# Attention scores from 32-row tiles of TensorE, with the groups overlapped

## The diff under test

The stacks go. After the rotation, each 128-row tile of q or k is transposed as a whole (four transposes for 16 heads), and its high and low parts are kept in `turned`: four heads lie in the four 32-row quarters of the partitions. The three products of a head are three matmuls of 32 rows, and the four heads of a group are issued one after another, each into a bank of its own. The causal mask of S is added by four matmuls of 32 rows in bf16, and the maximum of four heads is one VectorE instruction over four banks. The negated maximum is added to S^T by a fourth 32-row product. One exponential covers four banks. S of group g and S^T of group g-1 alternate on the same four banks ("fills"), with expert, sum and value matmuls between them. The projections of v use other banks, the transposes of x move to the end of the sequence before, and gate and up weights are loaded by quarter.

```diff
-                def stack(g):
-                    for h in range(GH):
-                        for j in range(2):
...
-                            for t in range(NT):
-                                last = nc.tensor.transpose(b[0:SPLIT, t * P:(t + 1) * P],
-                                                           parts[:, j, t, h].bitcast(F32), ident[:])
...
-                def scores(g, part):
...
-                            last = nc.tensor.matmul(b[:, col:col + width], stacks[0][0:SPLIT, h, t * P:(t + 1) * P],
-                                                    stacks[1][0:SPLIT, h, 0:width], start=True, stop=True)
+        S_FILLS = ((3,), (2, 0), (1,))
+        T_FILLS = ((0,), (1, 3), (2,))
...
+                def turn(n):
+                    t, j = TILES[n]
+                    b = acquire("turn", n)
+                    pe.wait_ge(qk_ready, START + 2 * NT * i + n + 1)
+                    for g in range(NG):
+                        last = nc.tensor.transpose(b[:, g * P:(g + 1) * P], qk[:, n % 2, g * P:(g + 1) * P], ident[:])
+                    last.then_inc(ring_full, 1)
+
+                def scores(g, fill):
+
+                    for s, value in quad_released(i, "s", g, fill):
+                        pe.wait_ge(s, value)
+                    banks = [bank_of("s", g, fill, h) for h in range(GH)]
...
+                    for t, col, width in s_blocks(fill):
+                        for a, c in ((0, 0), (0, 1), (1, 0)):
+                            for h, b in enumerate(banks):
+                                d = slice(HD * h, HD * (h + 1))
+                                nc.tensor.matmul(b[:, col:col + width], turned[a][d, 0, g, t * P:(t + 1) * P],
+                                                 turned[c][d, 1, g, 0:width], start=(a + c == 0), stop=False,
+                                                 skip_group_check=True)
+                        for j in range(4):
+                            for h, b in enumerate(banks):
+                                d = slice(HD * h, HD * (h + 1))
+                                last = nc.tensor.matmul(b[:, col + width - P:col + width], causal_parts[d, 0, j],
+                                                        causal_parts[d, 1, j], start=False, stop=(j == 3),
+                                                        skip_group_check=True)
+                    last.then_inc(ring_full, 1)
+
+                def scores_t(g, fill):
...
+                    for t, col, width in t_blocks(fill):
+                        for a, c in ((0, 0), (0, 1), (1, 0)):
+                            for h, b in enumerate(banks):
+                                d = slice(HD * h, HD * (h + 1))
+                                nc.tensor.matmul(b[:, col:col + width], turned[a][d, 1, g, t * P:(t + 1) * P],
+                                                 turned[c][d, 0, g, S - width:S], start=(a + c == 0), stop=False)
+                        for h, b in enumerate(banks):
+                            d = slice(HD * h, HD * (h + 1))
+                            last = nc.tensor.matmul(b[:, col:col + width], ones_r[d, :],
+                                                    shift_rows[d, S - width:S], start=False, stop=True)
+                    last.then_inc(ring_full, 1)
...
+                def exps(g, fill):
+                    act.wait_ge(*full(i, "t", g, fill, GH - 1))
...
+                    nc.scalar.activation(prob[:, :, to:to + width], ring[:, :, 0:width], ACT.Exp, scale=SCALE)\
+                        .then_inc(exp_done, 1)
...
-                            last = nc.vector.tensor_tensor_reduce(
-                                out=part, in0=part, in1=mask[:, S - width:S], scale=1.0, scalar=-3e38,
-                                op0=ALU.add, op1=ALU.max, accum_out=peak[:, t, 2 * pair + hh:2 * pair + hh + 1])
+                def peaks(g, fill):
+
+                    if fill == 0:
+                        dve.wait_ge(shift_lo, START + NG * i + g)
+                    dve.wait_ge(*full(i, "s", g, fill, GH - 1))
+                    for t, col, width in s_blocks(fill):
+                        nc.vector.tensor_reduce(peak[:, t], ring[:, :, col:col + width], AX_X, ALU.max)\
+                            .then_inc(s_read, 1)
...
+                for g in range(NG + 1):
+                    pair = g and (g < PAIRS or more)
+                    next_pair = g < NG and (g + 1 < PAIRS or more)
+                    if g < NG:
+                        scores(g, 0)
+                    if g == 0:
+                        project_v(2)
+                    else:
+                        shifts(g - 1)
+                        if g >= 2:
+                            values(g - 2, (0,))
+                        if pair:
+                            expert_gate_up(i, g, range(3, KC))
+                        if g >= 2:
+                            sums(g - 2, (0,))
+                        scores_t(g - 1, 0)
+                        if g == 1:
+                            project_v(3)
+                        else:
+                            values(g - 2, REST)
+                            sums(g - 2, REST)
+                        if pair:
+                            expert_turn(i, g)
+                    if g < NG:
+                        scores(g, 1)
+                        if g:
+                            expert_down(g)
                     if g:
+                        scores_t(g - 1, 1)
                     if next_pair:
                         expert_rows(i, g + 1)
+                        expert_gate_up(i, g + 1, range(1))
+                    if g < NG:
+                        scores(g, 2)
                     if next_pair:
+                        expert_gate_up(i, g + 1, range(1, 2))
+                    if g:
+                        scores_t(g - 1, 2)
+                    if next_pair:
+                        expert_gate_up(i, g + 1, range(2, 3))
```

More of the change, by code:

```diff
@@ L610, in bank @@
             return ctx.enter_context(nc.psum_tensor(name, [P, 512], F32))
-        ring = [bank(f"ring{j}") for j in range(4)]
+        ring = ctx.enter_context(nc.psum_tensor("ring", [P, 4, 512], F32))
         o_bank, sum_bank = bank("o_bank"), bank("sum_bank")
@@ L661, in stage_two @@
         wo_ready = count("wo_ready")
-        gu_in, dn_in = count("gu_in"), count("dn_in")
+        gu_in, dn_in = [count(f"gu_in{k}") for k in range(KC)], count("dn_in")
         xe_in, xeT_full, xeT_ready = sem("xe_in"), count("xeT_full"), count("xeT_ready")
@@ L666, in stage_two @@
         now_set, added = count("now_set"), sem("added")
[L670 to L696, removed]
@@ new lines, in stage_two, with s_blocks, t_blocks, v_use @@
+        T_FILLS = ((0,), (1, 3), (2,))
+        FILLS = len(S_FILLS)
+        def s_blocks(fill):
+            col = 0
+            for t in S_FILLS[fill]:
+                yield t, col, P * (t + 1)
+                col += P * (t + 1)
+        def t_blocks(fill):
+            col = 0
+            for t in T_FILLS[fill]:
+                yield t, col, P * (NT - t)
+                col += P * (NT - t)
+        TILES = [(t, j) for j in range(2) for t in range(NT)]
+        PAD = ((), None, 0)
+        def v_use(t):
+            return [(("v", t), v_ready, t + 1)]
@@ new lines, in qk_use, with turn_use, s_through, s_uses @@
+        def qk_use(n):
+            return [(("qk", n), rope_read, n + 1)]
+        def turn_use(n):
+            return [(("turn", n), turn_ready, n + 1)]
+        def s_through(fill):
+            return sum(len(tiles) for tiles in S_FILLS[:fill + 1])
+        def s_uses(g, fill):
+            return [(("s", g, fill, h), s_read, NT * g + s_through(fill)) for h in range(GH)]
+        def t_uses(g, fill):
+            return [(("t", g, fill, h), exp_done, FILLS * g + fill + 1) for h in range(GH)]
@@ L711, in stage_two @@
+        uses = qk_use(0)
+        for n in range(1, len(TILES)):
+            uses += qk_use(n) + turn_use(n - 1)
+        uses += v_use(0) + turn_use(len(TILES) - 1) + 3 * [PAD]
+        for g in range(NG + 1):
+            for fill in range(FILLS):
+                uses += (s_uses(g, fill) if g < NG else []) + (t_uses(g - 1, fill) if g else [])
         uses += [(("wo", t), wo_ready, t + 1) for t in range(NT)]
@@ L713, in stage_two, with quad_released, v_bank @@
         number = {name: m for m, (name, _, _) in enumerate(uses)}
-        assert RING_N % 4 == 0
-        each = {xo_lo: KC, rope_read: 2 * NT, v_ready: NT, q_ready: NH, k_ready: NH, s_read: S_N * NG,
-                shift_in[1]: 2 * NG, exp_done: EXPS * 2 * NG, wo_ready: NT}
+        ring_count = {name: sum(1 for u in uses[:m + 1] if u is not PAD and (u[0][0] not in "st" or u[0][-1] == GH - 1))
+                      for name, m in number.items()}
+        FULLS = ring_count["wo", NT - 1]
+        assert RING_N % 4 == 0 and number["s", 0, 0, 0] % 4 == 0 and number["wo", 0] % 4 == 0
```

(317 more changed lines are left out.)

309 lines of the change are left out of this document (109 added, 200 removed).

## The program it belongs to

```python
x = hidden_states                                   # (8, 512, 512)
xn = layernorm(x)
q, k, v = proj(xn, Wq), proj(xn, Wk), proj(xn, Wv)  # 16 heads x 32
q, k = rope(q), rope(k)
scores = einsum('bhqd,bhkd->bhqk', q, k) / sqrt(32)
scores = where(causal, -inf, scores)
out = einsum('bhqk,bhkd->bhqd', softmax(scores), v) @ Wo.T
# FFN on the first CAP = 64 assignments of each expert:
g = silu(x_ec @ w_gate); u = x_ec @ w_up; y = (g * u) @ w_down
result = x + out + scatter_add(y * weight) + shared_expert(xn)
```

## The kernel as it stood

| | |
|---|---|
| Time, median of 3 (lowest to highest) | 1504.95 us (1503.51 to 1505.48) |
| Profiled execution, its time and its span | 1501.36 us, 1499.7 us |
| TensorE matmul (PE) busy | 1415.6 us, 94% |
| TensorE weight load (PEld) busy | 976.9 us, 65% |
| VectorE (DVE) busy | 1011.1 us, 67% |
| ScalarE (ACT) busy | 488.3 us, 33% |
| GpSimd (POOL) busy | 514.7 us, 34% |
| Mean granted TensorE clock | 0.992 of full speed |

### One profiled run, no edit

One profiled execution on the slowest core, in us unless ns is written; L12 is line 12 of the kernel. 1 busy time (PEld: TensorE's weight loads), 2 busy tenths in 40 slices (PEclk: granted clock), 3 DMA queues, 4 the chain that ended last, 5 costly groups with the idle time before them and its releaser, 6 DMA issues.

```text
span 1499.7 us, 26201 instructions
## 1 busy us (share of the span) xinstructions
PE 1415.6 (94%) x8808; PEld 976.9 (65%) x8808; DVE 1011.1 (67%) x2722; ACT 488.3 (33%) x905; POOL 514.7 (34%) x1000
## 2 busy tenths in 40 slices
PE   6999999698999999999999999999999999999995
PEld 5878888574557655766575657565756675567553
DVE  4888887564857685668566846674768476847682
ACT  2222212013531453144314431443154315331532
POOL 0365465512521252135213421342143214321421
PEclk9999999899999999999999999999999999999998
DMA  5242431517763375337534752475247514761532
GB/s 191 85 141 98 142 125 58 193 14 229 235 213 75 120 232 195 78 132 229 182 77 144 236 171 69 144 249 165 62 145 255 168 53 158 243 176 42 183 99 35
DMA packets 140092, 219.15 MB, mean 146 GB/s; under 512 B 19152, under 2 KB 86224, under 8 KB 139936
## 3 DMA queue, kind: packets, MB, share of 16 engines
q1 hardware_dynamic: 123824, 191.75, 37.0%
q0 software_dynamic: 16144, 25.74, 9.4%
HBM read 183.77 MB, written 33.98 MB: 145 GB/s over the span
## 4 chain that ended last, share of the span: by engine, by line
PE 55%; issue 17%; DVE 3%; ACT 2%; POOL 2%; DMA 1%; DVEq 0%; POOLq 0%; ACTq 0%
PE ring L1157 8%; PE ea L1134 6%; PE ring L57 6%; PE ring L1237 6%; PE ring L1172 5%; PE eb L1134 5%; PE sum_bank L1202 5%; PE ring L1186 5%; PE o_bank L1202 5%; PE eb L1222 5%; DVE stack_q L1104 2%; DMA out_rows<-ye,now_s 1%; ACT stack_q L972 1%; PE ea L1142 1%; ACT prob L945 1%
## 5 line engine op out<-in xcount | busy, mean ns | idle before, releaser
L810 POOL TENSOR_TENSOR pool_idle<-pool_zero 128x1 f32<-128x1 f32 x296 | 68.1, 230 | 794.0 <-PE ea L1124 351.8
L1035 DVE CUSTOM_DVE_ANT_0 ring<-ring,mask 128x512 f32<-128x512 f32 (+3 forms) x512 | 234.4, 519 | 55.3 <-issue 55.3
L945 ACT ACTIVATE prob<-ring 128x512 f32<-128x512 f32 x320 | 163.4, 614 | 0.1
L57 PE MATMUL ring<-w_h,xo_h 128*128 128x512 f32 x384 | 154.8, 403 | 2.8 <-DVE xo_l L1058 1.4
L57 PE MATMUL ring<-w_h,xo_l 128*128 128x512 f32 x384 | 151.7, 395 | 0.0
L57 PE MATMUL ring<-w_l,xo_h 128*128 128x512 f32 x384 | 151.4, 394 | 0.0
L77 POOL DMA_INDIRECT slots<-entry,row_u x128 | 135.1, 1055 | 37.3 <-issue 37.3
L1042 DVE RECIPROCAL t<-sum_bank 128x512 f32<-128x512 f32 x32 | 107.4, 3358 | 59.2 <-PE sum_bank L1202 58.4
L1186 PE MATMUL ring<-stack_q,stack_k 98*128 98x512 f32 (+3 forms) x512 | 118.3, 350 | 19.6 <-ACT stack_q L972 10.1
L1157 PE MATMUL ring<-ident,parts 128*96 128x128 f32 x1024 | 123.6, 274 | 8.8 <-POOL parts L857 7.1
L1186 PEld LDWEIGHTS ring<-stack_q,stack_k 98*128 98x128 f32 x512 | 82.1, 188 | 68.9 <-issue 23.5
(11 more groups left out here) (157 smaller groups left out, 2613.3 us busy)
## 6 DMA issues: line engine op xcount, KB each, us to landing
wgu<-in_w_gate SPq DMA_DIRECT2D x64, 768.0 KB, 6.6
wgu<-in_w_up SPq DMA_DIRECT2D x64, 768.0 KB, 8.7
wdn<-in_w_down SPq DMA_DIRECT2D x64, 768.0 KB, 6.1
x_in<-in_x SPq DMA_DIRECT2D x8, 1024.0 KB, 6.0
xn_rows<-xn SPq DMA_DIRECT2D x8, 1024.0 KB, 4.5
out_rows<-y_out SPq DMA_DIRECT2D x32, 256.0 KB, 2.0
qk<-xn_rows SPq DMA_DIRECT2D x8, 1024.0 KB, 12.2
out_rows<-wo_out POOLq DMA_DIRECT2D x8, 1024.0 KB, 9.7
```

Source lines behind the costliest of these rows:

```text
L57: last = nc.tensor.matmul(out, left(a, c), right(b, c), start=(m == 0), stop=(m == len(terms) - 1))
L945: nc.scalar.activation(to, scores, ACT.Exp, scale=SCALE).then_inc(exp_done, 1)
L1035: last = nc.vector.tensor_tensor_reduce(out=part, in0=part, in1=mask[:, S - width:S], scale=1.0, scalar=-3e38, op0=ALU.add, op1=ALU.max, a ...
```

## Expected

The prediction took TensorE to set the time, busy for 1415.6 of 1499.7 us. It saves 105 to 135 us on scores and transposes and gives 30 to 50 us back: 1420 us, range 1365 to 1475.

## On the chip

New time over old: 1.0775, so slower.

The changed kernel takes 1621.34 us (median of 4 runs, 1610.44 to 1627.72), the kernel before 1504.23 us: the ratio is 1.0775, with a 95% interval of 1.0712 to 1.0837. The profiled execution is the fastest of the four, 1610.44 us with a span of 1608.8 us.

The account below looks back on a forecast made before the run.

Parts of the forecast that it names:

- the price of the 32-row tiles: TensorE's S, S^T and transposes: four 32-row matmuls side by side cost one; 6.5 to 7.4 us a group against 10.7.
- The rival that the prediction named: TensorE's four row tiles overlap only by half: 176 matmuls a group at 0.06 us each, 1580 us; slower had 0.13.
- what goes back: TensorE's waits for four shared banks and changes between array shapes: 1 to 1.5 us a group, 30 to 50 us.
- The lost work: VectorE and ScalarE, busy for two thirds at most, lose work, which costs nothing to leave.

## Review

### Why the prediction was wrong

The forecast was 1420 us, faster; measured were 1621.34 us against 1504.23 us.

**The main cause.** One VectorE instruction, the scaling of a sequence's first expert result, stands ahead of the eight rotations of q and k in the changed kernel, and behind them in the kernel before. It waits for the previous sequence's output to be added in DRAM (12.62 us from issue to landing in the sequence shown; VectorE waited 96.8 us in seven sequences), and the rotations, queued after it on VectorE, waited with it. TensorE, whose new order needs the first rotated tile after two projections, stood still for 71.3 us. With that one instruction put back behind the rotations the kernel took 1544.11 us: 77.2 of the 117.1 us. The Trainium skill's page "TensorE: Matmul & The Clock Gate", section "Architectural detail: the array is 16× 32×32, not 1× 128×128", calls ScalarE's and VectorE's queues strict FIFO; the trace agrees: the first rotation's projection was done at 786.8 us, and the rotation ran at 796.30 us, right behind the instruction that had waited.

**The second cause** is of the same kind on ScalarE: the copy of the next expert pair's rows stood behind an exponential that now reads four banks at once (up to 2048 elements in a row), and TensorE waited 51.6 us for it. With the copy and its transposes moved ahead alone the kernel took 1581.01 us; with both orders mended 1493.18 us, 0.9921 of the kernel before. That is 128.2 us below the changed kernel, so the two orders account for the whole slowdown.

**Nearly right: the price of the 32-row tiles.** The prediction took four 32-row matmuls to run side by side and put a group's scores S, their transposed form S^T and the transposes of q and k (a group is four heads, 32 groups in all) at 6.5 to 7.4 us, against 10.7 us read for the kernel before: 105 to 135 us saved. One group of the trace after has 1.15 + 1.55 + 0.79 us for the three fills of S (a fill is one use of the four banks), 1.13 + 1.31 + 0.68 us for those of S^T, and a quarter of eight times 0.36 us for the transposes: 7.3 us. Over the whole trace, counting each matmul from its start to the next one's start or its own end, these matmuls fell from 332.3 to 239.2 us, 10.4 to 7.5 us a group: 93.1 us saved. The rival that the prediction named, tiles that overlap only by half (1580 us), did not occur: four matmuls of 512 columns took 0.23 us, not 0.46.

**Wrong: what goes back.** This is the step that failed. The prediction gave 1 to 1.5 us a group, 30 to 50 us in all, to bank reuse and changes of array shape, and held that VectorE and ScalarE, losing work, cost nothing. Measured were 202.2 us: TensorE was idle for 134.9 us more, and its other matmuls, the same in number, were busy for 67.3 us more. Of the 219.0 us of idle time 122.9 are the two waits above. The lost work does cost nothing (VectorE's busy time fell from 1011.1 to 820.1 us), but the prediction judged these engines by busy time and did not go through their new order of instructions, wait by wait. The new orders of both engines stand in the full diff, though not in the lines printed here.

**Put too low: the matmuls that did not change.** Their 67.3 us are why TensorE's busy time fell by only 25.8 us. The projections and the output went from 365.9 to 399.1 us, the experts' gate and up products from 170.0 to 187.4 us. Part of it is the clock: these matmuls ran for 77.0 us at the lower level, against 7.1 us before, and the spacing there is 0.43 us in place of 0.23, which makes an estimated 33 us. The rest comes at full clock. With both orders mended the gate and up products never ran at the lower level and still took 185.3 us, 15.3 more than before; they are now issued in four pieces between other shapes, but whether that is the reason was not tried.

With both orders mended TensorE is busy for 1379.4 us, 36.2 less than before, at a clock of 0.969, and idle for 114.7 us, 30.6 more. So that kernel gains 10.5 us (1503.69 to 1493.18) and not the 84 us of the forecast: 95.3 us saved on the scores' matmuls, 89.7 us given back (59.1 us in the other matmuls, 30.6 us idle), still far above the 30 to 50 us; the difference is the 5.6 us between the spans of the two profiled executions. The two orders explain the slowdown, not the whole miss.

### What to carry to other kernels

When a change reorders an engine that has time to spare, go through its new queue instruction by instruction and ask of each wait what stands behind it: one instruction that waits 12 us for a DMA holds up everything queued after it, however low the engine's busy share. Ask at the same time how far the bottleneck engine runs ahead: the same move cost 0.2% where four projections were ahead and 71 us of standing TensorE where two were. A wait of the bottleneck can cost more than its length, when the clock is lower behind it: behind one of those waits, 8.85 us long, the matmuls were spaced 0.43 us in place of 0.23 for 4.6 us, at a granted clock of 0.50.

### What was not expected of the hardware

The lower clock was seen behind short waits too. In the kernel after, TensorE waits 1.98 us, works, waits 1.13 us, and then runs a dense row of matmuls at a granted clock of 0.50:

```profile
754.61 0.39 PE L1234 MATMUL ring<-turned_h 32*128 32x256 f32 x4 [1.98 <-ACT prob L947]
...
756.49 0.80 PE L1332 MATMUL ring<-w_h,xo_h 128*128 128x512 f32 x1 [1.13 <-ACT prob L947]
757.08 0.63 PE L1332 MATMUL ring<-w_l,xo_h 128*128 128x512 f32 x1
757.51 0.63 PE L1332 MATMUL ring<-w_h,xo_l 128*128 128x512 f32 x1
...
762.45 0.39 PE L1332 MATMUL ring<-w_h,xo_l 128*128 128x512 f32 x1
762.68 0.40 PE L1332 MATMUL ring<-w_h,xo_h 128*128 128x512 f32 x1
```

From 757 to 762 us the spacing is 0.43 us, then 0.23 again, with no gap between: thirteen matmuls lose about 0.2 us each, 2.6 us behind 3.1 us of waiting. A stretch at 0.50 stands behind this pair of waits in all eight sequences. Single waits of that length did not always have one: of the 23 waits of 1.88 to 1.97 us for the copy of the experts' rows, three did.
